# Two attention layers: the causal mask moved from TensorE into VectorE's maximum passes, with the slot schedule shifted

## What was changed

The score masks leave TensorE. A tile `later` holds zeros and, in its last 128 columns, -1e30 above the diagonal; VectorE adds it to a row block of scores in PSUM (in place) and takes the maximum in the same instruction, four instructions a head (512, 384, 128 and 256 columns) instead of three, and the two small instructions that gathered the block maxima fall away. The masks of the transposed scores stay on TensorE. The transposed scores come eight slots after the scores, everything behind them one slot later, and the phase has one more slot. The values of later batches are projected in odd slots at the end of the slot, and a tile's transposes come in even slots ahead of them.

```diff
-LAG = 7
+LAG = 8
+LOWEST = -3.0e38
-S_END = 142
+S_END = 143
 def v_at(s):
-    c, r = divmod(s - 6, 32)
+    c, r = divmod(s - 7, 32)
...
 def tr_at(s):
-        r = s - (32 * b + 71 if b < B - 2 else 121)
+        r = s - (32 * b + 70 if b < B - 2 else 121)
...
 def at_split(s):
-        if s == 8 * j + (20 if j % 4 == 3 else 22):
+        if s == 8 * j + (21 if j % 4 == 3 else 23):
...
-            def row_max(G, part, out, c0, n, k):
+            def row_max(G, part, i):
+                c = P * (i + 1)
+                region = ps[0][:, S_AT[i]:S_AT[i] + c]
                 dve.wait_ge(s_done, 3 * G + part + 1)
-                dve.tensor_reduce(out, ps[0][:, c0:c0 + n * k].rearrange("p (a k) -> p a k", k=k),
-                                  AX.X, ALU.max).then_inc(s_read, 1)
+                ins = dve.tensor_tensor_reduce(region, region, later[:, T - c:T], 1.0, LOWEST, ALU.add, ALU.max,
+                                               fm[:, G // QUAD % 2, G % QUAD, i:i + 1])
+                if i != 2:
+                    ins.then_inc(s_read, 1)
...
-                    row_max(s, 0, fm[:, Q % 2, h, 3:4], 0, 1, T)
+                    row_max(s, 0, 3)
...
-                    if h == 0 and Q >= 1:
-                        dve.wait_ge(fmax_done, 2 * Q)
-                    row_max(s, 1, bm[:, h, :], NB, 4, P)
-                    row_max(s, 2, fm[:, Q % 2, h, 1:2], 2 * NB, 1, 2 * P)
-                    if h == 3:
-                        dve.wait_ge(s_read, 3 * s + 3)
-                        dve.tensor_reduce(fm[:, Q % 2, :, 2], bm[:, :, 0:3], AX.X, ALU.max).then_inc(fmax_done, 1)
-                        dve.tensor_copy(fm[:, Q % 2, :, 0], bm[:, :, 3]).then_inc(fmax_done, 1)
+                    row_max(s, 1, 2)
+                    row_max(s, 1, 0)
+                    row_max(s, 2, 1)
...
             def scores(G, part):
-                def mask(a, n):
-                    return pe.matmul(ps[0][:, a:a + n], identb[:, :], masks[:, 0, 0:n],
-                                     start=False, stop=True, skip_group_check=True)
...
-                    one(3, True)
-                    mask(384, P).then_inc(s_done, 1)
+                    one(3).then_inc(s_done, 1)
                 elif part == 1:
-                    one(2, True)
-                    one(0, False)
-                    mask(768, 2 * P).then_inc(s_done, 1)
+                    one(2, stop=False)
+                    one(0, start=False).then_inc(s_done, 1)
                 else:
...
-                    one(1, True)
-                    mask(1152, P).then_inc(s_done, 1)
+                    one(1).then_inc(s_done, 1)
...
-                Q, part = divmod(s - 11, 4)
+                Q, part = divmod(s - 12, 4)
...
                     first_half(s)
+                values_in(s)
...
-                    if b < B - 2:
-                        pe.wait_ge(v_copied, TT * (b + 2) + t + 1)
+                    if b < B - 2 and t == 0:
+                        pe.wait_ge(swapped, 2 * GROUPS_QK * (b + 2))
+                    elif b < B - 2:
+                        pe.wait_ge(v_copied, TT * (b + 2) + t)
```

More of the change, by code:

```diff
@@ L293, in attention_phase @@
         wpiece = sb("wpiece", 204800, [P, SLOTS, 2, PIECE])
-        mneg = sb("mneg", 208896, [3 * QUAD * TT, 2, P], BF16)
-        masks = sb("masks", 209408, [P, 2, 2 * P], BF16)
+        mneg = sb("mneg", 146432, [3 * QUAD * TT, 2, P], BF16)
+        masks = sb("masks", 208896, [P, 2 * P], BF16)
+        later = sb("later", 209408, [P, T], BF16)
         identb = sb("identb", 210432, [P, P], BF16)
         fm = sb("fm", 210688, [P, 2, QUAD, TT])
-        bm = sb("bm", 210816, [P, QUAD, 4])
         mp = sb("mp", 210880, [P, 3, QUAD * TT], BF16)
@@ L347, in attention_phase @@
         v_copied = sem("v_copied")
-        s_done, s_read, fmax_done = sem("s_done"), sem("s_read"), sem("fmax_done")
+        s_done, s_read = sem("s_done"), sem("s_read")
         mp_step, mp_done, maxt_done, max_neg = sem("mp_step"), sem("mp_done"), sem("maxt_done"), sem("max_neg")
@@ L470, in _ @@
             sp.dma_start(ident[:, :], ident_in).then_inc(const_in, 16)
-            sp.dma_start(at[:, :], mask_in).then_inc(const_in, 16)
+            sp.dma_start(at[:, :], mask_in[:, 0:T]).then_inc(const_in, 16)
+            sp.dma_start(un[:, 0:8, :].rearrange("p a b -> p (a b)"), mask_in[:, T:T + 2 * P]).then_inc(const_in, 16)
             if split_x:
@@ L602, in max_planes @@
                 f = fm[:, Q % 2, :, :].rearrange("p h i -> p (h i)")
-                pool.wait_ge(fmax_done, 2 * Q + 2)
                 pool.wait_ge(s_read, 3 * QUAD * (Q + 1))
@@ L668, in _ @@
                     rest(n)
-                if s % 4 == 2 and s >= 14 and (s - 14) // 4 < NQUADS:
-                    normalise((s - 14) // 4)
+                if s % 4 == 3 and s >= 15 and (s - 15) // 4 < NQUADS:
+                    normalise((s - 15) // 4)
                 if s % 32 == 24 and 56 <= s < 32 * B:
@@ L698, in _ @@
                     pool.tensor_tensor(split(i, 1), m.made[:, p % 2, :], split(i, 0).bitcast(F32), ALU.subtract).then_inc(lo_made, 1)
-                if not split_x and s % 32 == 13 and s // 32 + 1 < B:
+                if not split_x and s % 32 == 14 and s // 32 + 1 < B:
                     load(s // 32 + 1)
@@ L816, in _ @@
                 if n == 2:
-                    act.wait_ge(const_in, 32)
+                    act.wait_ge(const_in, 48)
                     act.activation(identb[:, :], ident[:, :], ACT.Copy).then_inc(consts, 1)
-                    act.activation(flat(masks), at[:, :], ACT.Copy).then_inc(consts, 1)
+                    act.activation(later[:, :], at[:, :], ACT.Copy).then_inc(consts, 1)
+                    act.activation(masks[:, :], un[:, 0:8, :].rearrange("p a b -> p (a b)"), ACT.Copy).then_inc(consts, 1)
                 if split_x and 4 <= n < 4 + KT:
@@ L1023, in _ @@
                 if s < NH:
+                    if s == 0:
+                        dve.wait_ge(consts, 4)
                     if h == 0 and Q >= 2:
                         dve.wait_ge(mp_done, Q - 1)
-                    row_max(s, 0, fm[:, Q % 2, h, 3:4], 0, 1, T)
+                    row_max(s, 0, 3)
                 n = qk_at(s - 4)
@@ L1029, in _ @@
                     plane_low(n)
[L1030 to L1033, removed]
+                if s % 4 == 2 and s >= 14 and (s - 14) // 4 < NQUADS:
+                    by_token((s - 14) // 4)
+                if s % 8 == 4 and s >= 20:
+                    by_channel((s - 20) // 8)
                 i = o_at(s - 3)
@@ L1127, in first_half @@
             def first_half(s):
-                n, v, o = qk_at(s), v_at(s), o_at(s)
+                n, o = qk_at(s), o_at(s)
                 if n is not None:
@@ L1141, in first_half, with values_in @@
                     queries_keys(n, (0, 1))
+                if o is not None:
+                    b, t = divmod(o, TT)
+                    if t == 0:
+                        pe.wait_ge(w_done[3], KT)
+                        pe.wait_ge(v_copied, TT * (b + 2))
+                        if b >= 1:
+                            pe.wait_ge(tile_done, TT * b)
+                    else:
+                        pe.wait_ge(o_read, o)
+                    project_out(o, (0, 1))
+            def values_in(s):
+                v = v_at(s)
                 if v is not None:
@@ L1152, in first_half @@
                         pe.wait_ge(v_copied, v)
-                        if b >= 2:
-                            pe.wait_ge(tile_done, TT * (b - 2) + t)
+                    if b >= 2:
+                        pe.wait_ge(tile_done, TT * (b - 2) + t + 1)
                     project_values(v, range(KT))
[L1156 to L1165, removed]
             def second_half(s):
@@ L1188, in scores, with one @@
                 q, c0 = G // QUAD, G % QUAD * T
-                def one(i, start):
+                def one(i, start=True, stop=True):
                     return pe.matmul(ps[0][:, S_AT[i]:S_AT[i] + P * (i + 1)],
@@ L1193, in one @@
                                      ks[0:ROWS, q % RING, c0:c0 + P * (i + 1)],
-                                     start=start, stop=False, skip_group_check=True)
-                def mask(a, n):
-                    return pe.matmul(ps[0][:, a:a + n], identb[:, :], masks[:, 0, 0:n],
-                                     start=False, stop=True, skip_group_check=True)
+                                     start=start, stop=stop, skip_group_check=True)
                 if G >= 1:
@@ L1241, in mask @@
                 def mask(a, n):
-                    return pe.matmul(ps[1][:, a:a + n], identb[:, :], masks[:, 1, 0:n],
+                    return pe.matmul(ps[1][:, a:a + n], identb[:, :], masks[:, 0:n],
                                      start=False, stop=True, skip_group_check=True)
@@ L1279, in _ @@
                     queries_keys(n, (k,))
-            pe.wait_ge(consts, 3)
+            pe.wait_ge(consts, 4)
```

(2 more changed lines are left out.)

## The computation

```python
q, k, v = (proj(w) for w in (wq, wk, wv))            # B, heads, T, 16
q, k = rope(q), rope(k)
scores = einsum('bnth,bnsh->bnts', q, k) * 16 ** -0.5
scores = where(causal, scores, -inf)
attn = softmax(scores, axis=-1)
out = einsum('bnts,bnsh->bnth', attn, v) @ wo.T
x = layernorm(x + out)
```

## The kernel as it stood

| | before |
|---|---|
| time, median of 3 runs | 1735.1 us (1734.56 to 1735.75) |
| profiled execution: its time, its span | 1741.67 us, 1739.9 us |
| mean granted TensorE clock | 0.954 of full speed |
| TensorE matmul busy | 1559.7 us (90%) |
| VectorE busy | 973.2 us (56%) |
| ScalarE busy | 727.1 us (42%) |
| GpSimd busy | 836.8 us (48%) |
| maximum passes on VectorE, 512 x 1 and 256 x 1 (L925, to fm) | 279.1 us, x512 |
| maximum passes on VectorE, 512 in four blocks (L925, to bm) | 175.5 us, x256 |
| score masks on TensorE (L1197) | 175.7 us, x768 |
| one slot: first score matmul at 303.59 us, the next head's at 308.13 us | 4.54 us |

### Profiler output for the unedited kernel

The page is one execution under the profiler, slowest core; times in us unless marked ns, Lnnn a source line. Parts: engine busy times, 40 slices in busy tenths (PEclk is TensorE's granted clock), DMA queues, the critical chain, the costliest instruction groups (busy, mean ns, idle before and its releaser), DMA issues. The chain is left out here.

```text
span 1739.9 us, 26244 instructions
## 1 busy us (share of the span) xinstructions
PE 1559.7 (90%) x9634; PEld 1052.3 (60%) x9634; DVE 973.2 (56%) x1752; ACT 727.1 (42%) x1298; POOL 836.8 (48%) x1070
## 2 busy tenths in 40 slices
PE   6779989989987789999999999867999999999796
PEld 4445555555554467878888888744565555555365
DVE  6556656657545648741141323476666766756547
ACT  4356646745644534421121122134654653654410
POOL 5236536635733458878177284341541531532233
PEclk9789999999998889999999999989999999999898
DMA  5454564564577454231040140255334444366531
GB/s 184 133 133 122 145 148 133 150 178 129 164 213 193 153 197 131 90 134 36 30 141 7 62 167 14 90 148 156 102 98 117 116 119 139 110 168 190 136 121 73
DMA packets 160399, 220.48 MB, mean 127 GB/s; under 512 B 16656, under 2 KB 122384, under 8 KB 156304
## 3 DMA queue, kind: packets, MB, share of 16 engines
q1 hardware_dynamic: 151312, 187.61, 38.0%
q0 software_dynamic: 5120, 29.36, 5.1%
q10 hardware_dynamic: 3840, 1.84, 0.4%
HBM read 151.91 MB, written 66.06 MB: 125 GB/s over the span
## 5 line engine op out<-in xcount | busy, mean ns | idle before, releaser
L925 DVE TENSOR_REDUCE m_a_fm<-banks 128x1 f32<-128x512 f32 (+1 forms) x512 | 279.1, 549 | 140.6 <-PE banks L1197 140.6
L1191 PE MATMUL banks<-m_a_ks,m_a_qs 96*128 96x512 bf16 (+3 forms) x1024 | 261.0, 312 | 43.2 <-DVE m_a_fm L925 26.8
L1236 PE MATMUL banks<-m_a_qs,m_a_ks 99*128 99x512 bf16 (+3 forms) x1024 | 238.4, 311 | 32.4 <-DMA m_a_qs<-m_a_mneg 27.7
L925 DVE TENSOR_REDUCE m_a_bm<-banks 128x4 f32<-128x512 f32 x256 | 175.5, 686 | 126.4 <-PE banks L1197 124.9
L784 ACT ACTIVATE m_a_pt<-banks 128x512 f32<-128x512 f32 x256 | 152.0, 594 | 193.1 <-PE banks L1242 191.7
L1236 PEld LDWEIGHTS banks<-m_a_qs,m_a_ks 99*128 99x128 bf16 x1024 | 91.9, 100 | 208.7 <-issue 102.5
L786 ACT ACTIVATE m_a_pt<-banks 128x768 f32<-128x768 f32 x256 | 207.2, 809 | 5.2 <-PE banks L1242 5.1
L1266 PE MATMUL banks<-m_a_pt,m_a_vaug 128*17 128x512 f32 (+3 forms) x2048 | 183.5, 455 | 4.1 <-ACT m_a_pt L786 2.2
L122 PE MATMUL banks<-m_x_hi,m_part 128*128 128x512 f32 x448 | 176.9, 395 | 7.0 <-DVE m_pl L1674 3.9
L1197 PE MATMUL banks<-m_a_masks,m_a_identb 128*128 128x128 bf16 (+1 forms) x768 | 175.7, 244 | 0.0
L124 PE MATMUL banks<-m_x_hi,m_part 128*128 128x512 f32 x448 | 175.4, 392 | 0.0
(11 more groups left out here) (245 smaller groups left out, 3273.1 us busy)
## 6 DMA issues: line engine op xcount, KB each, us to landing
m_a_qs<-q_planes SPq DMA_DIRECT2D x64, 192.0 KB
m_a_ks<-k_planes SPq DMA_DIRECT2D x64, 192.0 KB
x<-m_y SPq DMA_DIRECT2D x44, 256.0 KB, 2.9
m_a_wpiece<-in_w SPq DMA_DIRECT2D x84, 128.0 KB, 3.1
m_a_wpiece<-in_mean_w SPq DMA_DIRECT2D x84, 128.0 KB, 6.2
m_raw<-in_w SPq DMA_DIRECT2D x21, 512.0 KB, 7.7
m_raw<-in_mean_w SPq DMA_DIRECT2D x21, 512.0 KB, 7.2
q_planes<-m_pl SPq DMA_DIRECT2D x24, 384.0 KB, 2.8
```

What stands on the lines that cost most here:

```text
L925: dve.tensor_reduce(out, ps[0][:, c0:c0 + n * k].rearrange("p (a k) -> p a k", k=k), AX.X, ALU.max).then_inc(s_read, 1)
L1191: return pe.matmul(ps[0][:, S_AT[i]:S_AT[i] + P * (i + 1)], qs[0:ROWS, q % RING, c0 + i * P:c0 + (i + 1) * P], ks[0:ROWS, q % RING, c0:c0 ...
L1236: return pe.matmul(ps[1][:, ST_AT[j]:ST_AT[j] + T - P * j], ks[0:rows, q % RING, c0 + j * P:c0 + (j + 1) * P], qs[0:rows, q % RING, c0 + P ...
```

## On the chip

Run time stayed within half a per cent, down by 0.36%.

The changed kernel takes 1727.8 us (median of 6 runs, 1724.1 to 1729.6) beside 1734.8 us for the kernel before (6 runs): a ratio of 0.9964, 95% interval 0.9947 to 0.9980. It is faster by some 7 us, far less than the 50 us that were forecast, and outside the range.

What follows compares the result with a forecast made beforehand. TensorE was taken to set the pace in the two attention phases. Sum: 1735 - 45 (masks) - 18 (DMA waits) + 4 (extra slots) + 9 (later maxima) = 1685 us, range 1662 to 1713 us.

Steps and rivals of the forecast that it cites:

- the masks' term: Score masks off TensorE in both attention phases: 45 us gained, less 9 us for later maxima from VectorE, 36 us.
- the slots' term: Later transposed scores: 18 us of waits gone, less 4 us for one extra slot per phase, 14 us.
- What a mask costs: TensorE issue: 0.12 us for a 256-column mask, about 0.23 us a slot for 512 columns, 58 us over 256 slots.
- What remains of it: Of 58 us saved on TensorE, 45 stay; some returns as waits, above all at the query and key projection's bank.
- 9 us for VectorE: Four two-operand passes add an estimated 0.6 us a slot; later maxima may delay their transposing matmul, 9 us added.
- the swap: Projection of queries and keys waiting for its bank: named as where most of the returned saving goes, without its own size.
- The later transposed scores: One more slot for the maxima's DMA: 18 of 25.8 us of TensorE waits in the two attentions gone.
- The value projections and transposes: Moving the value projections keeps one slot between each transpose and its successor: nothing gained or lost.
- its rival: VectorE's two-operand passes run at half rate, about 2 us more a slot, ending near 1850 us; chance of slower 0.11.

## Review

### Why the prediction was wrong

**The main cause.** Most of what the change took off TensorE came back as waits of TensorE. The masks did cost it what was counted: its work between the first and last scores fell by 56.0 us. But its idle time there rose by 43.1 us, and the time fell by 7 us where 50 were forecast. With the masks moved alone the kernel took 1715.2 us beside 1733.2 (0.9% faster); with the slots shifted alone 1740.9 beside 1733.2 (0.5% slower). The forecast had both as larger gains: 36 us for the masks and 14 us for the slots. So the masks' term was some 20 us too large, and the slots' term had the wrong sign and missed by some 22.

**What a mask costs: right.** The forecast read 0.12 us for a 256-column mask from start to start and 0.23 us a slot, 58 us in all. The measured work saved was 56.0 us. Busy time would have misled: the profile's page gives the score masks 175.7 us.

**What remains of it: mis-sized.** Of 58 us the forecast kept 45, less 9 for VectorE. With the masks moved and no slot shifted, some 16 us were kept. In slots without a long wait the saving does arrive: in the second attention four slots that hold neither queries nor keys took 15.05 us before and 13.92 with the masks moved, 0.28 us a slot, and four slots beside the projection of queries and keys took 15.73 and 14.93, 0.20 a slot. In one of the latter four TensorE waits for ScalarE, which copies the swapped halves of the last projection out of the PSUM bank that all projections share, and that wait grew from 0.45 to 0.68 us, by what a slot's masks cost: there the saving is given back whole. Over both phases TensorE's idle time rose by 27.0 us with the masks alone. The waits for the swap rose from 19.5 to 29.6 us, those of the score matmuls for the maximum passes from 29.4 to 33.6, those for the split (VectorE's subtraction that leaves the low half of a tile which TensorE transposed) from 17.3 to 21.4; the waits for the DMA that brings the row maxima into the query stack stayed (25.8 and 28.2). The forecast named the swap and did not price it. The rest of the difference between 58 and 16 us is not located. With the slots shifted as well, the swap's waits fell to 7.9 us, and others took their place.

**The later transposed scores: the step that failed.** The transposed scores follow the scores by eight slots instead of seven. The forecast took the 25.8 us of waits for the maxima's DMA as a delay that one more slot hides, and counted 18 us as gone. The waits did vanish, to 0.2 us, and the slots alone made the kernel slower. The scores, their maxima, the DMA, the transposed scores and the release and reload of the stacks form a loop. A stack holds the queries and keys of a quad, which is four heads, and there are buffers for four quads: the stack of quad Q + 4 can be loaded only when the transposed scores of quad Q are through. A larger lag takes time from the second half of the loop and gives it to the first. Where slots are short, the wait only changes its name. In the second attention TensorE waits 5.9 us in slot 15 of the kernel before for the maxima (first line), and 6.3 us in slot 16 of the changed kernel for the stack (second line); with the slots shifted and the masks left on TensorE that wait is 5.8 us.

```profile
1199.04 0.61 PE L1236 MATMUL banks<-m_a_qs,m_a_ks 99*128 99x512 bf16 x1 [5.89 <-DMA m_a_qs<-m_a_mneg]
...
1195.55 0.58 PE L1197 MATMUL banks<-m_a_ks,m_a_qs 96*128 96x512 bf16 x1 [6.29 <-DMA m_a_ks<-k_planes]
```

Over both phases the waits for stacks rose from 0.7 to 17.4 us. In the first attention the stack, released a slot later, also goes into the queue just ahead of pieces of a later phase's weights, and TensorE's products with the values waited 24.3 us for an exponential that stood behind such a piece on ScalarE. With the pieces issued first those waits fell to 2.7 us, but the waits for stacks, splits and GpSimd's parts of the maxima rose by 26.4 us and the kernel took 1731.8 us beside 1733.2.

**The value projections and transposes: counted as nothing, wrong.** The forecast put this move at nothing, since one slot stays between each transpose and its successor. It does. But the transposes came a slot nearer to the stores of the last query and key planes (the bf16 parts from which the stacks are loaded), and the split of a batch's first two tiles overwrites the buffer that these stores read. TensorE's waits for the split rose from 17.3 to 32.2 us. With a buffer of their own for the split's result in the second attention, the wait there fell from 14.3 to 5.3 us and the changed kernel took 1716.5 us beside 1733.2 for the kernel before, a ratio of 0.9910. The masks alone have 0.9909. So the slots' loss of some 8 us is about what this wait cost, and the rest of the shifted slots, the later lag above all, comes out at about nothing, where 14 us were counted. The kernel before already showed the risk: it waited 14.3 us for that split in its first attention.

**VectorE: the term was too large, and its rival did not come.** The forecast added 9 us for later maxima, and feared passes at half rate; the pass over 512 elements took 700 ns (the plain maximum 685). The Trainium skill, page "VectorE: DVE Perf Modes", section "Two Vector instructions with no wait between them", says that an operation that also writes out its accumulator is two instructions; the trace agrees, with 1024 reads of 141 ns. The same page, section "The TRN2 errata — SBUF-src ops pay a fixed extra latency per instruction", gives a VectorE addition of two fp32 tensors as (N + 151) / 0.96 ns, by which 512 elements are estimated at 691 ns. The pass here is not that operation (it adds a bf16 tile to fp32 scores in PSUM and takes the maximum), but the trace is close, with 700 ns. VectorE's busy time rose by 50.1 us over 256 slots, 0.20 us a slot where 0.6 was estimated: the reads overlap the next pass, and the two small instructions that fell away had taken 26.2 us. With plain maximum passes in the second attention alone the time changed by nothing that can be told (ratio to the kernel before 0.9958 against 0.9964), and TensorE's waits for VectorE there fell by 4.5 us. The longer waits for the maxima ahead of their transpose (23.7 us beside 6.7) appear with plain passes and later slots too (16.2 us), so more than half of that rise belongs to the slots; which of the shifted VectorE operations causes it was not isolated.

**The granted clock: no term.** The forecast had no term for it. In the two attention phases the granted TensorE clock stood at the lower of its two levels (1.2 instead of 2.4 GHz) for 113.2 us in the trace of the kernel before and for 144.7 us in that of the changed kernel, and the work done there rose from 87.2 to 103.7 us. A 512-column matmul of a projection takes about 0.43 us from start to start at the lower level and 0.23 at the upper, so about half of the rise, an estimated 8 us, is work that took twice its time; the 56.0 us saved are what is left after it. The mean granted clock of the runs agrees in direction: 0.955 to 0.965 in the 31 runs of the kernel before that stand beside the experiments, 0.950 to 0.952 with the masks alone, 0.950 to 0.955 with the slots alone, 0.940 to 0.950 with the whole change. No run held the clock fixed, so its share is not shown by an experiment.

**What stays open.** In the first attention, where TensorE's idle time rose from 71.4 to 97.4 us, only the order of pieces and stacks was tried. No kernel was run with the later lag and the transposes of before, so that the lag alone nets about nothing is an inference from two runs (the split in its own buffer, and the masks alone). Why the masks alone kept 16 of 58 us is known in part: 27.0 us went into idle time. By the two traces that leaves some 30 us; the two profiled executions are 29 us apart, the medians of the runs 18, and the granted clock may be part of this.

### What to carry to other kernels

Price a saving on the busiest engine in each kind of slot: where the slot ends in a wait for another engine's chain, the saving there is worth nothing, however busy the engine is on average. Before a wait is counted as gained by more distance between two stages, follow the loop: if the later stage frees a buffer that the earlier one needs, more distance at one end is less at the other. And when an operation moves by a slot, look at every buffer that it overwrites, not only at its neighbours in the same bank. A new long wait on TensorE can cost more than its length: look at the granted clock behind it.

### What the runs showed of the hardware

The accumulator's read after a maximum pass on VectorE (141 ns) added nothing that can be seen when another pass followed: after the 512-element pass that starts at 1542.98 us the next pass starts at 1543.58, together with the read.

```profile
1542.98 0.69 DVE L929 CUSTOM_DVE_ANT_0 banks<-banks,m_a_later 128x512 f32<-128x512 f32 x1
1543.58 0.14 DVE L929 DVE_READ_ACCUMULATOR2_ANT m_a_fm<- 128x1 f32 x1
1543.58 0.60 DVE L929 CUSTOM_DVE_ANT_0 banks<-banks,m_a_later 128x384 f32<-128x384 f32 x1
```

The start-to-start distance is 0.60 us, shorter than the pass itself; behind a plain maximum of the kernel before, which has no such read, it was 0.61 us (302.17 to 302.78).

The granted clock fell during TensorE's longest waits and stayed low for some time behind them. In the second attention of the changed kernel TensorE waited 6.3 us for a stack, until 1195.55 us, and the clock stood at 0.50 of full speed (1.2 GHz) from 1191.2 to 1204.9 us; it waited 8.7 us for a split, until 1543.21 us, and the clock stood at 0.50 from 1539.4 to 1546.2 us. The first line has that stretch (busy us of PE, PEld, DVE, ACT and POOL, then the clock), the others TensorE's matmuls in it and behind it:

```profile
1539.40:1546.20 6.80, 2.99 (x7) 2.44 (x8) 2.50 (x9) 0.00 (x0) 0.00 (x0) 0.50 0.45 138
...
1543.77 0.63 PE L124 MATMUL banks<-m_wv_lo,m_x_hi 128*128 128x512 f32 x1
1544.20 0.63 PE L125 MATMUL banks<-m_wv_hi,m_x_lo 128*128 128x512 f32 x1
...
1546.51 0.40 PE L125 MATMUL banks<-m_wv_hi,m_x_lo 128*128 128x512 f32 x1
1546.74 0.40 PE L123 MATMUL banks<-m_wv_hi,m_x_hi 128*128 128x512 f32 x1
```

From start to start these take 0.43 us at the lower level and 0.23 us at the upper.

It was also not expected that 384 KB of planes, stored behind 768 KB of stacks and beside the tiles' stores, would hold a buffer for 12 us (issued at 1530.30 us, landed at 1542.29), where the median landing of such a store was 6.6 us in the kernel before and 7.0 us in the changed one.
